# A five-step gated graph kernel on eight cores: neighbour terms turned from a projected column, a third edge row on TensorE, smaller first loads, new stage order

### What does this kernel compute?

```python
# L0: gated recurrence, 5 steps
m = adj @ h
av = concat([m, m], -1)
u3 = h @ u3_w.T + u3_b
z = sigmoid(av @ w3_w.T + w3_b + u3)
r = sigmoid(av @ w4_w.T + w4_b + u3)
hv = tanh(av @ w5_w.T + w5_b + (r * h) @ u5_w.T + u5_b)
h = (1 - z) * h + z * hv
# L1: attention
h = x @ W
e = leaky_relu((h @ a_src)[:, :, None] + (h @ a_dst)[:, None, :], 0.2)
e = where(adj + eye == 0, -1e9, e)
x1 = elu(softmax(e, -1) @ h)
# L2: Chebyshev, three powers of adj (the same matrix twice)
y = sum_k (adj^k x) @ W_k
# L3: edge scores, normalised over the whole 512 x 512 plane of a sample
e = (x @ a_i)[:, :, None] + (x @ a_j)[:, None, :]
e = (e - mean(e)) * rsqrt(var(e) + 1e-14) * adj + adj
alpha = softmax(leaky_relu(e, 0.2), axis=1)
x3 = sigmoid(alpha @ x)
# after every layer: x = layernorm(x + layer(x))
```

### What does the change do?

The row of neighbour terms is no longer a product with a folded matrix `w_dst`; four transposes of the projection's last column, broadcast, make it. With `w_dst` goes its product in `fold` and its copy. The second sample's edge tile 1 takes the way through TensorE as tiles 2 and 3 did; the row products there become transposes, and the offset, split into high and low parts on VectorE, is added by two fp32r products. The loads of the first sample come in two halves, `u5T` moves from the `keep` pack to the `late` pack, and the gate weights `w4T` are a transfer of their own ahead of the second sample, `w5T` and `w3T` behind it. The warm-up has 8 products (before: 12), and 6 unused products stand ahead of the last gathers. The stage lists of TensorE, ScalarE and VectorE are in another order; the stages that they hold are otherwise the same.

```diff
-ON_PE = (2, 3)
+ON_PE = (1, 2, 3)
-            u5_b=(260, 261), u5T=(261, 389))
-LATE = dict(a_src=(0, 1), a_dst=(1, 2), a_i=(2, 3), a_j=(3, 4), w_gatT=(4, 132))
+            u5_b=(260, 261))
+LATE = dict(a_src=(0, 1), a_dst=(1, 2), a_i=(2, 3), a_j=(3, 4), w_gatT=(4, 132), u5T=(132, 260))
...
-            sp.dma_start(x_all[:, 0], x_nat[0]).then_inc(x_loaded[0], 16)
-            sp.dma_start(adjT[:, 0, 0:HT, :], adj_tr[0]).then_inc(adjT_loaded[0], 16)
-            sp.dma_start(adjT[:, 0, HT:NT, :], adj_tr[1]).then_inc(adjT_loaded[1], 16)
-            sp.dma_start(adjT[:, 1, 0:HT, :], adj_tr[2]).then_inc(adjT_loaded[2], 16)
-            sp.dma_start(adjT[:, 1, HT:NT, :], adj_tr[3]).then_inc(adjT_loaded[3], 16)
-            gates_end, end = TEMP["w3T"][1], TEMP["cheb"][1]
-            sp.dma_start(temp[:, 0:gates_end], temp_pack[:, 0:gates_end]).then_inc(gates_loaded, 16)
-            sp.dma_start(x_all[:, 1], x_nat[1]).then_inc(x_loaded[1], 16)
+            sp.dma_start(x_all[:, 0, 0:HT], x_nat[0, 0]).then_inc(x_first_loaded, 16)
+            quarter(0, 0)
+            sp.dma_start(x_all[:, 0, HT:NT], x_nat[0, 1]).then_inc(x_loaded[0], 16)
+            quarter(0, 1)
+            quarter(1, 0)
+            quarter(1, 1)
+            weights("w4T", "w4T", w4_loaded)
+            sp.dma_start(x_all[:, 1].rearrange("p (a t) d -> p a t d", a=2),
+                         x_nat[1].rearrange("a p t d -> p a t d")).then_inc(x_loaded[1], 16)
+            weights("w5T", "w3T", gates_loaded)
             sp.dma_start(late[:, :], late_pack).then_inc(late_loaded, 16)
...
-            def keep_warm(g, nth, products):
-                pe.wait_ge(edge_scores_ready[1], 1)
+            def keep_warm(products):
+                pe.wait_ge(normal_ready[2][1], 2)
                 for _ in range(products):
-                    mm(prow_bank(1)[:, 0:P], mean_of[:, :], mean_of[:, :], start=True, stop=True)
+                    mm(gather_bank(1, 0)[:, 0:P], mean_of[:, :], mean_of[:, :], start=True, stop=True)
...
             def fold():
-                mm(psum[:, 0:P], k["w_gatT"], k["a_dst"].to_broadcast([P, P]), start=True, stop=True)
...
             def near_row(g):
-                pe.wait_ge(folded_copied, 1)
-                pe.wait_ge(x_copied[g], 2 + 2)
-                mm(near_bank(g)[:, :], w_dst[:, :], x1T[g], start=True, stop=True).then_inc(near_ready[g], 1)
+                pe.wait_ge(projection_copied[g], 2)
+                for t in range(NT):
+                    last = nc.tensor.transpose(near_bank(g)[:, tile(t)], gatN[g][:, t, D + 1:D + 2].to_broadcast([P, P]),
+                                               ident)
+                last.then_inc(near_ready[g], 1)
...
                 for t in range(NT):
                     mm(edge_bank(j)[:, tile(t)], pq_cols[1][:, t, 0:1].to_broadcast([P, P]), ident, start=(t == 0),
-                       stop=False, skip_group_check=True)
+                       stop=False, is_transpose=True, skip_group_check=True)
             def edge_offset(j):
-                pe.wait_ge(pair_steps[1], 8)
-                mm(edge_bank(j)[:, :], ident, c_one[1][:, j:j + 1].to_broadcast([P, N]), start=False, stop=True,
+                if j == ON_PE[0]:
+                    pe.wait_ge(weight_steps, 9)
+                pe.wait_ge(pair_steps[1], 10)
+                mm(edge_bank(j)[:, :], ident_r[:, :], c_hi[:, j:j + 1].to_broadcast([P, N]), start=False, stop=False,
+                   skip_group_check=True)
+                mm(edge_bank(j)[:, :], ident_r[:, :], c_lo[:, j:j + 1].to_broadcast([P, N]), start=False, stop=True,
                    skip_group_check=True).then_inc(edge_rows_ready[1], 1)
...
-                    (warm_up, 12), (start_turn, 0, 0), (start_turn, 0, 1), (state_part, 0, 0, 0),
-                    (state_part, 0, 0, 1), (message_high, 0, 0, 0, 0), (message_high, 0, 0, 0, 1),
+                    (warm_up, 8), (start_turn, 0, 0), (start_turn, 0, 1), (message_high, 0, 0, 0, 0),
+                    (state_part, 0, 0, 1), (message_high, 0, 0, 0, 1), (message_high, 0, 0, 1, 0),
+                    (message_high, 0, 0, 1, 1), (state_part, 0, 0, 0), (r_high, 0, 0, 0), (r_high, 0, 0, 1),
...
-                    (gather, 0, 0), (gather, 0, 1), (pair_means, 1), (edge_row, 3), (pair_sums, 1), (pair_row, 1),
-                    (gather, 0, 2), (gather, 0, 3), (edge_row, 2), (edge_offset, 2), (edge_offset, 3), (gather, 1, 0),
-                    (gather, 1, 1), (gather, 1, 2), (gather, 1, 3)):
+                    (gather, 0, 1), (pair_means, 1), (pair_row, 1), (edge_row, 1), (pair_sums, 1), (gather, 0, 2),
+                    (gather, 0, 3), (edge_offset, 1), (edge_row, 2), (edge_row, 3), (edge_offset, 2),
+                    (edge_offset, 3), (keep_warm, 6), (gather, 1, 0), (gather, 1, 1), (gather, 1, 2), (gather, 1, 3)):
...
+            def w4_sum():
+                dve.wait_ge(w4_loaded, 16)
+                tt(w_sum[:, 0:D], w["w4T"][:, 0:D], w["w4T"][:, D:2 * D], ALU.add).then_inc(sums_ready, 1)
...
+            def column_parts():
+                dve.wait_ge(pair_steps[1], 8)
+                cp(c_hi[:, :], c_one[1][:, :]).then_inc(pair_steps[1], 1)
+                dve.wait_ge(pair_steps[1], 9)
+                rest(c_lo[:, :], c_one[1][:, :], c_hi[:, :]).then_inc(pair_steps[1], 1)
...
-                    (pair_offsets, 1), (pair_variance, 1), (column_terms, 1), (spread_inverse,), (direct_scores, 0),
-                    (direct_maximum, 0), (direct_scores, 1), (column_minimum, 1, 0), (direct_maximum, 1),
-                    (column_shift, 1, 0), (sigmoid_residual, 0, 0), (column_minimum, 1, 1), (sigmoid_residual, 0, 1),
+                    (column_terms, 1), (column_parts,), (direct_scores, 0), (spread_inverse,), (direct_maximum, 0),
+                    (edge_scores, 1, 1), (column_minimum, 1, 0), (sigmoid_residual, 0, 0), (column_shift, 1, 0),
```

More of the change, by code:

```diff
@@ L258, in _, with quarter, weights @@
         def _(sp):
-            sp.dma_start(x_all[:, 0], x_nat[0]).then_inc(x_loaded[0], 16)
-            sp.dma_start(adjT[:, 0, 0:HT, :], adj_tr[0]).then_inc(adjT_loaded[0], 16)
-            sp.dma_start(adjT[:, 0, HT:NT, :], adj_tr[1]).then_inc(adjT_loaded[1], 16)
-            sp.dma_start(adjT[:, 1, 0:HT, :], adj_tr[2]).then_inc(adjT_loaded[2], 16)
-            sp.dma_start(adjT[:, 1, HT:NT, :], adj_tr[3]).then_inc(adjT_loaded[3], 16)
-            gates_end, end = TEMP["w3T"][1], TEMP["cheb"][1]
-            sp.dma_start(temp[:, 0:gates_end], temp_pack[:, 0:gates_end]).then_inc(gates_loaded, 16)
-            sp.dma_start(x_all[:, 1], x_nat[1]).then_inc(x_loaded[1], 16)
+            def quarter(a, part):
+                sp.dma_start(adjT[:, a, part * HT:(part + 1) * HT, :], adj_tr[2 * a + part]).then_inc(
+                    adjT_loaded[2 * a + part], 16)
+            def weights(first, last, loaded):
+                a, b = TEMP[first][0], TEMP[last][1]
+                sp.dma_start(temp[:, a:b], temp_pack[:, a:b]).then_inc(loaded, 16)
+            sp.dma_start(x_all[:, 0, 0:HT], x_nat[0, 0]).then_inc(x_first_loaded, 16)
[8 more added lines that the diff above has]
+            weights("w5T", "w3T", gates_loaded)
             sp.dma_start(late[:, :], late_pack).then_inc(late_loaded, 16)
             sp.dma_start(w_ext[:, 0:D], w_gat).then_inc(gat_loaded, 16)
-            sp.dma_start(temp[:, gates_end:end], temp_pack[:, gates_end:end]).then_inc(temp_loaded, 16)
+            weights("cheb", "cheb", temp_loaded)
             sp.dma_start(mask[:, :, :], adj_nat).then_inc(adjN_loaded, 16)
@@ new lines, in _ @@
+                    (candidate_part, 0, 0, 0), (candidate_state, 0, 0, 0), (z_sum, 0, 0, 1),
+                    (candidate_part, 0, 0, 1), (candidate_state, 0, 0, 1), (message_low, 1, 0, 1, 0),
+                    (message_low, 1, 0, 1, 1), (candidate_part, 1, 0, 0), (state_part, 1, 0, 0), (r_high, 1, 0, 0),
+                    (r_low, 1, 0, 0), (state_part, 1, 0, 1), (r_high, 1, 0, 1), (r_low, 1, 0, 1),
+                    (candidate_part, 1, 0, 1), (to_natural, 0, 0, 0), (to_natural, 0, 0, 1), (z_sum, 1, 0, 0),
@@ new lines, in _ @@
+                    (z_sum, 1, 0, 1), (message_high, 0, 1, 1, 0), (message_high, 0, 1, 1, 1),
+                    (candidate_state, 1, 0, 0), (message_high, 0, 1, 0, 0), (state_part, 0, 1, 0),
+                    (candidate_state, 1, 0, 1), (message_low, 0, 1, 0, 0), (message_high, 0, 1, 0, 1),
+                    (message_low, 0, 1, 0, 1), (message_low, 0, 1, 1, 0), (message_low, 0, 1, 1, 1),
+                    (state_part, 0, 1, 1), (r_high, 0, 1, 0), (to_natural, 1, 0, 0), (to_natural, 1, 0, 1),
@@ new lines, in _ @@
+                    (r_low, 0, 1, 0), (r_high, 0, 1, 1), (r_low, 0, 1, 1), (message_high, 1, 1, 0, 0),
+                    (message_high, 1, 1, 0, 1), (z_sum, 0, 1, 0), (z_sum, 0, 1, 1), (message_high, 1, 1, 1, 0),
+                    (message_high, 1, 1, 1, 1), (message_low, 1, 1, 1, 0), (message_low, 1, 1, 0, 0),
```

(63 more changed lines are left out.)

375 lines of the change are left out of this document (153 added, 222 removed).

### Where does the old version spend its time?

One profiled execution on the slowest core, in us unless ns is written; L12 is line 12 of the kernel. 1 busy time (PEld: TensorE's weight loads), 2 busy tenths in 40 slices (PEclk: granted clock), 3 DMA queues, 4 the chain that ended last, 5 costly groups with the idle time before them and its releaser, 6 DMA issues.

```text
span 149.6 us, 3179 instructions; the slowest of 8 cores (147.8 to 149.6 us)
## 1 busy us (share of the span) xinstructions
PE 138.0 (92%) x1094; PEld 131.4 (88%) x1094; DVE 113.5 (76%) x421; ACT 96.0 (64%) x251; POOL 13.3 (9%) x40
## 2 busy tenths in 40 slices
PE   7997999999999999999999997999999999998820
PEld 7876999999999999999899874999999999994810
DVE  0339999999997799999998998914803398459961
ACT  3166877487887399782999955995133588119671
POOL 2000000000000000003000033000303100310150
PEclk9999999999999999999999999999999999999996
DMA  4999100000000000000000000000000000000012
GB/s 120 246 260 346 46 7 2 0 4 0 0 0 4 0 0 0 7 0 0 0 4 0 0 2 2 4 0 0 4 0 0 0 4 0 0 0 2 4 36 104
DMA packets 2319, 4.53 MB, mean 30 GB/s; under 512 B 256, under 2 KB 1152, under 8 KB 2176
## 3 DMA queue, kind: packets, MB, share of 16 engines
q1 hardware_dynamic: 2160, 4.13, 9.1%
q10 hardware_dynamic: 144, 0.20, 0.5%
HBM read 3.81 MB, written 0.52 MB: 29 GB/s over the span
## 4 chain that ended last, share of the span: by engine, by line
PE 74%; DVE 10%; DMA 7%; issue 3%; POOL 2%; SPq 2%; POOLq 1%; ACT 1%; DVEq 0%
PE bank L293 14%; PE bank L504 13%; PE bank L289 8%; PE bank L290 8%; DMA x_all<-x_nat 7%; PE bank L343 6%; PE bank L345 6%; PE bank L493 5%; PE bank L469 3%; PE bank L429 3%; PE bank L553 2%; DVE stats L1046 2%; PE bank L463 2%; POOL rstd L1332 1%; DVE moments L1057 1%
## 5 line engine op out<-in xcount | busy, mean ns | idle before, releaser
L504 PE MATMUL bank<-lifted,adjT 128*128 128x130 f32 x192 | 23.0, 275 | 0.0
L1332 POOL TENSOR_TENSOR rstd<-moments,minus_half 128x2 f32<-128x2 f32 x16 | 11.3, 707 | 128.0 <-DVE moments L1057 128.0
L504 PEld LDWEIGHTS bank<-lifted,adjT 128*128 128x128 f32 x192 | 22.2, 191 | 0.0
L343 PE MATMUL bank<-adjT_hi,hN_hi 128*128 128x256 f32 x72 | 19.0, 290 | 0.0
L345 PE MATMUL bank<-adjT_lo,hN_hi 128*128 128x256 f32 x72 | 18.5, 283 | 0.0
L289 PE MATMUL bank<-mT_hi,w_hi 128*128 128x256 f32 x60 | 17.9, 300 | 0.0
L290 PE MATMUL bank<-mT_hi,w_lo 128*128 128x256 f32 x60 | 16.9, 283 | 0.0
L293 PE MATMUL bank<-mT_lo,w_hi 128*128 128x256 f32 x60 | 16.5, 284 | 0.0
L345 PEld LDWEIGHTS bank<-adjT_lo,hN_hi 128*128 128x128 f32 x72 | 13.8, 191 | 0.0
L343 PEld LDWEIGHTS bank<-adjT_hi,hN_hi 128*128 128x128 f32 x72 | 13.7, 191 | 0.0
L293 PE MATMUL bank<-adjT_hi,hN_lo 128*128 128x256 f32 x72 | 13.0, 284 | 0.0
(11 more groups left out here) (171 smaller groups left out, 357.9 us busy)
## 6 DMA issues: line engine op xcount, KB each, us to landing
adjT<-adj_tr SPq DMA_DIRECT2D x4, 256.0 KB, 7.8
mask<-adj_nat SPq DMA_DIRECT2D x1, 1024.0 KB, 10.6
x_all<-x_nat SPq DMA_DIRECT2D x2, 256.0 KB, 7.4
out<-x_all SPq DMA_DIRECT2D x4, 128.0 KB, 2.1
temp<-temp_pack SPq DMA_DIRECT2D x1, 448.0 KB, 8.9
temp<-temp_pack SPq DMA_DIRECT2D x1, 384.0 KB, 8.7
keep<-keep_pack ACTq DMA_DIRECT2D x1, 194.5 KB, 5.1
late<-late_pack SPq DMA_DIRECT2D x1, 66.0 KB, 9.4
```

What stands on the lines that cost most here:

```text
L343: mm(messages_in(g, a), hN_hi[g][:, j, :], adjT_hi[:, a, j, :], start=(j == 0), stop=False, skip_group_check=True)
L504: last = mm(cheb_rows(g, power, b)[:, t, :], adjT[:, b, j, tile(t)], lifted[g][:, nth, j, :], start=False, stop=(j == NT - 1), skip_group_ ...
L1332: tt(rstd[i][g][:, tiles], moments[i][g][:, tiles, 1], minus_half[:, tiles], ALU.pow).then_inc(rstd_ready[g], 1)
```

### What were the times without the change?

| what | value |
|---|---|
| median of 3 executions | 150.99 us (150.98 to 154.57) |
| profiled execution, its time | 151.41 us |
| its span, the slowest core | 149.6 us (cores 147.8 to 149.6) |
| TensorE products busy | 138.0 us (92%), 1094 instructions |
| VectorE, ScalarE busy | 113.5 us (76%), 96.0 us (64%) |
| 7 to 14 us: TensorE busy, DMA | 5.53 of 7.00 us, 0.99 busy at 298 GB/s |
| 14 to 85 us: TensorE busy | all of it, 71.0 us |
| 85 to 94 us: TensorE, VectorE busy | 8.07, 8.40 of 9.00 us |
| 94 to 127 us: TensorE busy | 32.98 of 33.00 us |
| 127 to 140 us: TensorE, VectorE busy | 11.47, 9.30 of 13.00 us |
| 140 to 149.6 us: TensorE busy, granted clock | 3.01 of 9.60 us, 0.85 |
| chain that ended last | TensorE 74%, VectorE 10%, DMA 7% |

### What happened to the run time?

The kernel now needs 1.0% more time.

The changed kernel took 152.57 us (median of 4 executions, 152.06 to 152.78) against 150.99 us: 1.0104 times the kernel before, 95% interval 1.0088 to 1.0119. It is 1.6 us slower, outside the predicted range.

What follows compares the result with a forecast made beforehand. TensorE bounds about 14 to 85 us, loads the start, a VectorE, ScalarE and gather chain the end. Gains 0.6 + 0.5 + 0.2 + 0.4 = 1.7 us from 150.99 gave 149.3; predicted 149.2, range 147.4 to 150.8.

Steps and rivals of the forecast that it cites:

- the orders: Reordered stages may close some of the 0.9 us idle between 85 and 94 us, or open small waits; nothing counted.
- the strongest risk: TensorE's saturated stretch: a product ahead of its operand some twenty times at 0.13 us, giving 152.0 us; no separate chance.
- The neighbour row: First sample, saturated stretch: four broadcast transposes of 0.49 us replace a 1.01 us product, gaining 0.5 us; second sample nothing.
- The folding product's 0.2 us: On TensorE, the folding product that disappears was to gain 0.2 us.
- The start: Before the saturated stretch: fewer bytes loaded ahead, first gate's weights sooner, one state product moved behind the messages; 0.6 us gain.
- The edges: Edge layer near the end: one VectorE pass of about 0.7 us saved, two splitting operations at 0.15 us each; 0.4 us gain.
- The six unused products: Ahead of the last gathers: expected to fit where TensorE was idle 1.40 us; no time counted.

### Why was the prediction wrong?

I predicted a gain of 1.7 us, 149.3 us by the sum, and the kernel took 152.57 us. Most of the 3.3 us between them are three things: about 1.6 us for a shorter warm-up, 1.2 us for the new stage orders, and 0.5 us of a gain at the neighbour row that did not come.

**The main cause, and the step that failed first.** The warm-up went from 12 to 8 unused products. I named that cut in my account of the change and gave it no term in the sum, without a reason. With 12 products back and all else as changed, the kernel took 150.76 us, not 152.57 us, and 1.000 of the kernel before. The same cut alone in the kernel before cost 1.0 us (1.0068, interval 1.0045 to 1.009). The mechanism is in the timelines: with 8 products TensorE is done by 4.9 us and waits for loads; on some cores the products that follow run every 427 ns, not every 216 ns. Core 0 of the changed kernel had just reached the full rate at the end of its warm-up (pieces 111 ns apart, 213 ns before) and lost it again at 7.5 us: the granted clock is 0.59 between 7.0 and 10.5 us, after TensorE had been busy for 1.50 of the 3.50 us before. Cores 1 and 3 ended their warm-up at the half rate and ran their messages at it. In the four kernels profiled with 12 products no core of 32 ran all its first wide products at the half rate, in the four with 8 products 11 of 32 did (3, 5, 2 and 1). Two cores that got their last operand at the same time (6.50 and 6.52 us) started their gate products at 12.74 us with the half rate and at 11.48 us without it. Which cores are slow is not explained: cores 0 and 7 had both reached the full rate and then waited 1.71 and 1.70 us, and only core 0 lost it. On every core of both kernels the pieces of the warm-up products start 213 ns apart at first, and 111 ns apart where the full rate was reached before they ended; what makes a core go over was not shown.

**Why a few cores decide.** The metric is the slowest of eight cores. In the changed kernel the median core was only 0.3 us later than before at its end (149.0 against 148.7 us), while three cores with the slow first products ended at 150.1 to 150.9 us. The profile of one of the other cores, or a mean over cores, would hide most of this cost.

**The step that failed besides: the orders.** I predicted that reordered stages might close idle time between 85 and 94 us or open small waits, and counted nothing. From the start of the second sample's last step to the last lifting product the kernel now takes 1.2 us more (53.40 us before, 54.62 us after, on every core). With the three old lists back from the second sample's first normalised turn on, this was 53.78 us, and with 12 warm-up products as well the kernel took 149.88 us, 0.9 us less than with the new lists. The 0.4 us left in that stretch go with one pair of ScalarE stages that kept its new order: an exponential waits for VectorE ahead of the copy that TensorE's projection needs (TensorE waits 0.7 us there, 0.2 us before). That was read from the traces, and no run isolated it. As the strongest risk I had named some twenty waits of 0.13 us where TensorE is never idle. The 0.13 us was my estimate, and no run shows it: between 14 and 85 us TensorE's products are busy for 70.67 of 71.0 us on core 0, and the one wait that its profile lists there is 0.3 us, at the neighbour row for ScalarE's copy of the projection. The total of that risk was close to the measured time by luck (152.0 us), as its cause was another: the waits stand behind 85 us, where attention, normalisation and the Chebyshev products of two samples meet. With TensorE's list alone put back the kernel took 153.97 us, so that list is not the cost by itself; ScalarE's and VectorE's alone were not run.

**The neighbour row.** I predicted 0.5 us for the first sample, from 1.01 us for the product and 0.49 us for four transposes. The durations hold (0.86 and 0.49 us to the start of the next product), but the transposes read the projection after ScalarE's copy, and so they started 0.45 us later behind their forerunner than the product did. With the old product back (and 12 warm-up products) the time was 1.0015 of the kernel before, against 1.000. For the second sample I had counted nothing, and there both ways took 1.53 us from the turn ahead to the weighing behind. A product that starts at once was replaced by one that is shorter and starts later. The folding product's 0.2 us is consistent with what is left.

**The start.** I predicted 0.6 us from 0.32 MB less ahead of the second sample, from the first gate's weights coming sooner, and from one product moved. With 12 warm-up products the median core starts the second sample's last step at 73.9 us, not 74.9 us (one execution each); with the old neighbour product and the folding product back as well it is 74.0 us, so that 0.8 us are the start's. The mechanism fits and its size was somewhat too small: in the kernel before, five cores waited 0.58 to 0.94 us for the second sample ahead of the gate products, and the other three 0.64 us for the split weights. In the changed kernel itself the slow first products took the gain back (76.2 us on the slowest core, against 75.9 us).

**The edges.** I predicted 0.4 us; from the root of the variance to the last gather it is 0.3 us (10.02 against 9.73 us). Tile 1 lost a pass of about 0.7 us (0.74 and 0.68 us before, 0.68 us after), and the two operations that split the offsets cost 0.3 us, as estimated: each starts 0.21 to 0.26 us behind the one ahead, and the direct pass starts 0.10 us behind a last one of 0.16 us. TensorE's part became cheaper (one row of transposes 0.60 us, of products 1.06 us; the offsets of tiles 2 and 3 1.11 us, 1.89 us before). That was read from the traces, and no run isolated it. The six unused products ahead of the last gathers fit into a wait, as predicted: they take 1.50 us, and TensorE then waits 0.35 us more for the first of them.

The terms that came true give, with the cost in the attention and Chebyshev stretch, about nothing (1.0 + 0.3 against 1.2 us), which is what the run with 12 warm-up products measured; the warm-up is the rest.

### What carries over to other kernels?

Here 12 unused products at the start were enough and 8 were not, and no number between or above was tried. The cut cost 1.0 us in the kernel before, and it was paid on some cores only: in the four kernels profiled with 8 products, one to five of eight cores ran all their first wide products at 427 ns. A cut there is checked on every core, by the time from one product to the next. A replacement that is shorter on its own engine is costed from the moment when its operands exist: here four transposes of 0.49 us for a product of 0.86 us started 0.45 us later. In these hand-written lists an exponential that waited 1.83 us for VectorE held up the two copies behind it on ScalarE: an order is tested, and put back, with the lists of the engines that feed it.

### What did the runs show of the hardware that was not expected?

- The granted clock in the profile did not tell the rate at the start. It reads 1.00 from 0 to 3.5 us on all eight cores of the changed kernel, while the pieces of their warm-up products start 213 ns apart, and those of the same shape 111 ns apart at the full rate. Core 1 of the changed kernel reads 1.00 between 7.0 and 10.5 us, while its four first messages take 1.92 us, as slow as on core 0, where they take 1.78 us and the clock reads 0.59.
- The same program with nearly the same waits got the full rate on one core and the half rate on another in one execution: cores 0 and 7 ended their warm-up at the full rate and waited 1.71 and 1.70 us, and ran their messages at 427 and 216 ns; cores 1 and 6 ended it at the half rate, waited 1.24 and 1.15 us, and ran them at 427 and 216 ns, core 6 having reached the full rate in the two turns ahead of its wait (the second turn took 0.30 us on core 6, 0.42 us on core 1).
